# Two more chunks without their 27th gather: ScalarE fetches rows one by one

**Profile.** The page is one execution under the profiler, slowest core; times in us unless marked ns, Lnnn a source line. Parts: engine busy times, 40 slices in busy tenths (PEclk is TensorE's granted clock), DMA queues, the critical chain, the costliest instruction groups (busy, mean ns, idle before and its releaser), DMA issues.

```text
span 557.1 us, 11455 instructions
## 1 busy us (share of the span) xinstructions
PE 515.0 (92%) x2691; PEld 482.8 (87%) x2691; DVE 304.2 (55%) x802; ACT 263.5 (47%) x763; POOL 399.6 (72%) x427
## 2 busy tenths in 40 slices
PE   1778999899999989999999999999999998999997
PEld 0667989799899979989998899989889997999895
DVE  5786546455464645535465454545545464555765
ACT  5895535345353434444353444434444353454562
POOL 6777777777777777777777777777777777777700
PEclk9999999999999999999999999999999999999999
DMA  6884221121212112121211212121121211112200
GB/s 187 262 268 109 58 56 56 54 55 54 61 56 55 54 54 56 55 59 55 55 54 54 56 57 58 54 55 55 54 57 57 56 55 56 55 54 58 53 12 1
DMA packets 27878, 38.01 MB, mean 68 GB/s; under 512 B 15168, under 2 KB 17232, under 8 KB 27824
## 3 DMA queue, kind: packets, MB, share of 16 engines
q0 software_dynamic: 13536, 27.75, 17.4%
q1 hardware_dynamic: 9200, 9.32, 5.6%
q10 hardware_dynamic: 5088, 0.33, 0.6%
HBM read 37.35 MB, written 0.01 MB: 67 GB/s over the span
## 4 chain that ended last, share of the span: by engine, by line
PE 63%; DMA 16%; issue 9%; POOL 6%; ACT 2%; DVE 2%; ACTq 0%; POOLq 0%; SPq 0%; DVEq 0%
DMA rows<-in_tbl_dram,idx 12%; PE gram L301 8%; PE acc L286 7%; PE acc_x_turned L286 7%; PE acc_x_turned L271 6%; POOL rows L246 6%; PE acc L287 6%; PE acc L288 6%; PE acc_x_turned L287 6%; PE acc_x_turned L288 6%; DMA arena<-in_w_dram 3%; ACT w_high L513 1%; PE misc L331 1%; PE misc L346 1%; PE misc L342 1%
## 5 line engine op out<-in xcount | busy, mean ns | idle before, releaser
L246 POOL DMA_INDIRECT rows<-in_tbl_dram,idx x423 | 399.4, 944 | 130.9 <-issue 112.2
L525 ACT ACTIVATE arena<-gram 32x108 f32<-32x108 f32 x504 | 126.8, 252 | 69.9 <-PE gram L301 60.6
L656 DVE TENSOR_TENSOR arena<-gram,arena 32x108 f32<-32x108 f32 x504 | 133.4, 265 | 28.0 <-ACT arena L525 22.5
L634 DVE TENSOR_TENSOR x_split<-acc_x_turned,x_split 128x512 fp32r<-128x512 f32 (+1 forms) x112 | 75.2, 671 | 126.7 <-ACT x_split L504 125.5
L504 ACT CAST x_split<-acc_x_turned 128x512 fp32r<-128x512 f32 (+1 forms) x112 | 63.9, 571 | 115.5 <-PE acc_x_turned L271 108.8
L271 PE MATMUL acc_x_turned<-ident,rows 128*128 128x128 f32 x423 | 74.0, 280 | 36.2 <-DMA rows<-in_tbl_dram,idx 25.6
L271 PEld LDWEIGHTS acc_x_turned<-ident,rows 128*128 128x128 f32 x423 | 54.4, 141 | 55.2 <-DMA rows<-in_tbl_dram,idx 26.2
L286 PE MATMUL acc_x_turned<-w_high,x_split 128*128 128x512 f32 x216 | 98.9, 458 | 1.2 <-DVE x_split L634 1.2
L286 PE MATMUL acc<-w_high,x_split 128*128 128x512 f32 x216 | 98.4, 456 | 0.4 <-DVE x_split L634 0.4
L287 PE MATMUL acc_x_turned<-w_low,x_split 128*128 128x512 f32 x216 | 86.6, 401 | 0.0
L301 PE MATMUL gram<-x_split 128*128 128x256 f32 x504 | 86.2, 293 | 0.2 <-DVE w_low L648 0.2
(11 more groups left out here) (92 smaller groups left out, 376.5 us busy)
## 6 DMA issues: line engine op xcount, KB each, us to landing
fetched_rows<-in_tbl_dram SPq DMA_DIRECT2D x1152, 0.5 KB
arena<-in_w_dram SPq DMA_DIRECT2D x27, 256.0 KB, 3.5
rows<-in_tbl_dram,idx POOLq DMA_INDIRECT x423, 2.5
packed<-in_dense_ctx_dram ACTq DMA_DIRECT2D x64, 2.0 KB
arena<-in_w_tail_dram SPq DMA_DIRECT2D x2, 256.0 KB, 3.4
arena<-in_W_top_dram SPq DMA_DIRECT2D x2, 256.0 KB, 4.2
arena<-in_w_tail_dram SPq DMA_DIRECT2D x1, 224.0 KB
idx<-in_ids_dram ACTq DMA_DIRECT2D x14, 13.5 KB
```

Of the source, the lines that this page charges most:

```text
L246: nc.gpsimd.indirect_dma_start(rows[:, slot, :], None, t[f"tbl_{f}"], bass.IndirectOffsetOnAxis(ap=idx[par][:, f:f + 1], axis=0),).then_in ...
L525: nc.scalar.mul(d, banks[q % len(banks)][a:a + FP, :, 0, a:a + NF].rearrange("p t g -> p g t"), 0.5).then_inc(gram_half, 1)
L634: nc.vector.tensor_tensor(xs[par][:, 1, :, a:a + n], xt[:, 0:n, :].rearrange("p f s -> p s f"), xs[par][:, 0, :, a:a + n].bitcast(F32), AL ...
L656: ins = nc.vector.tensor_tensor(d, banks[q % len(banks)][a:a + FP, :, 1, a:a + NF].rearrange("p t g -> p g t"), d, ALU.add)
```

**Old kernel.**

| | before |
|---|---|
| median of 3 runs | 559.89 us (559.0 to 560.64) |
| the profiled execution, its own time | 558.94 us |
| its span in the profile | 557.1 us |
| PE busy | 515.0 us (92%) |
| POOL busy | 399.6 us (72%), 423 gathers |
| ACT busy | 263.5 us (47%) |
| DVE busy | 304.2 us (55%) |
| granted TensorE clock | 1.0 throughout |

**Reference program.**

```python
e = jnp.stack([tbl_0[ids[:, 0]], ..., tbl_26[ids[:, 26]]], axis=1)   # (2048, 27, 128)
interactions = jnp.einsum('bfd,bgd->bfg', e, e)
z = concatenate([e.reshape(B, -1), interactions[:, triu_i, triu_j]], axis=1)
h = jnp.concatenate([z, dense_ctx], axis=1)          # (2048, 3823)
h = jnp.maximum(h @ W_top1 + b_top1, 0.0)            # 512 wide
h = jnp.maximum(h @ W_top2 + b_top2, 0.0)            # 256 wide
y = h @ W_top3
```

**Patch.** Chunk 8's and chunk 14's 27th table are fetched row by row by ScalarE, each into a buffer of its own, with row numbers loaded into registers 16 at a time. SyncE takes chunk 13 instead of chunk 14. GpSimd so leaves out the 27th gather of eleven chunks instead of nine (421 gathers instead of 423). ScalarE issues its 256 DMAs from chunk 2 on, at the ends of the groups: 3, 3, 3, 4, 5, 0 and 4 of them in the seven groups of a chunk. The loop over chunks in ScalarE's program is unrolled for it.

```diff
-FETCH_CHUNKS = (3, 4, 6, 7, 9, 10, 12, 14, 15)
+FETCH_CHUNKS = (3, 4, 6, 7, 9, 10, 12, 13, 15)
+ACT_CHUNKS = (8, 14)
+IDS_BY_ACT = 16
+ROWS_IN_GROUP = (3, 3, 3, 4, 5, 0, 4)
...
+        fetched_by_act = sb("fetched_by_act", [P, len(ACT_CHUNKS), P])
...
             for c in range(2, NC):
-                gathers(c // 2, c % 2, but=(FETCHED,) if c in FETCH_CHUNKS else ())
+                gathers(c // 2, c % 2, but=(FETCHED,) if c in FETCH_CHUNKS + ACT_CHUNKS else ())
...
+                elif by_act(c, f):
+                    n = ACT_CHUNKS.index(c)
+                    pe.wait_ge(rows_by_act[n], 16 * P)
+                    source = fetched_by_act[:, n, :]
...
+            def fetches():
+
+                table = t[f"tbl_{FETCHED}"].rearrange("v d -> (v d)").bitcast(U8)
+                for n in range(len(ACT_CHUNKS)):
+                    for r in range(P):
+                        if r % IDS_BY_ACT == 0:
+                            if n == 0 and r == 0:
+                                act.wait_ge(offsets_done, 1)
+                            _, offsets = nc.values_load_multi_w_load_instructions(
+                                fetch_ids[FETCHES + n:FETCHES + n + 1, r:r + IDS_BY_ACT], engines=[mybir.EngineType.Activation],
+                                min_val=0, max_val=(t[f"tbl_{FETCHED}"].shape[0] - 1) * ROW_BYTES,
+                                skip_runtime_bounds_check_because="ids are row numbers of their tables")
+                        act.dma_start(fetched_by_act[r:r + 1, n, :].bitcast(U8),
+                                      table[bass.ds(offsets[r % IDS_BY_ACT], ROW_BYTES)].rearrange("(o b) -> o b", o=1)
+                                      ).then_inc(rows_by_act[n], 16)
+                        yield
...
                     if g == 6:
                         relu1(1 - par, c - 1)
+                    if not first:
+                        for _ in range(ROWS_IN_GROUP[g]):
+                            next(row_by_row, None)
...
-            with act.Fori(1, NC // 2 - 1) as m:
-                for par in range(2):
-                    chunk(m, par)
+            for c in range(2, NC - 2):
+                chunk(c // 2, c % 2)
```

More of the change, by code:

```diff
@@ L105, in mlp_tower @@
         fetched = sb("fetched_rows", [P, FETCH_BUFFERS, P])
-        fetch_ids = sb("fetch_ids", [FETCHES, P], t["ids"].dtype)
+        fetch_ids = sb("fetch_ids", [FETCHES + len(ACT_CHUNKS), P], t["ids"].dtype)
+        fetched_by_act = sb("fetched_by_act", [P, len(ACT_CHUNKS), P])
         idx = [sb(f"idx{i}", [P, NF], t["ids"].dtype) for i in range(2)]
@@ L130, in mlp_tower @@
         fetch_ids_in, offsets_done = sem("fetch_ids_in"), sem("offsets_done")
+        rows_by_act = [sem(f"rows_by_act{n}") for n in range(len(ACT_CHUNKS))]
         fetched_rows = [sem(f"fetched_rows{n}") for n in range(FETCHES)]
@@ L177, in by_sp, with by_act @@
             return f == FETCHED and c in FETCH_CHUNKS
+        def by_act(c, f):
+            return f == FETCHED and c in ACT_CHUNKS
         def gathers_of_slot(slot, c, f):
-            return sum(n % SLOTS == slot and not by_sp(n // NF, n % NF) for n in range(c * NF + f + 1))
+            return sum(n % SLOTS == slot and not (by_sp(n // NF, n % NF) or by_act(n // NF, n % NF)) for n in range(c * NF + f + 1))
         USES = 2 * NF // SLOTS
@@ L218, in _ @@
                     sp.dma_start(stage.rearrange("p (k n) -> p k n", n=H2), w2_tiles[k - NK]).then_inc(w_in[k % STAGE], 16)
-                if STAGE <= k < STAGE + FETCHES:
+                if STAGE <= k < STAGE + FETCHES + len(ACT_CHUNKS):
                     n = k - STAGE
-                    sp.dma_start(fetch_ids[n:n + 1, :], ids[FETCH_CHUNKS[n], :, FETCHED].rearrange("(o p) -> o p", o=1),
+                    sp.dma_start(fetch_ids[n:n + 1, :], ids[(FETCH_CHUNKS + ACT_CHUNKS)[n], :, FETCHED].rearrange("(o p) -> o p", o=1),
                                  allow_slow_non_contiguous=True).then_inc(fetch_ids_in, 16)
@@ L490, in _ @@
         def _(act):
+            def fetches():
[13 more added lines that the diff above has]
+                        yield
+            row_by_row = fetches()
             def load_ids(par, c):
@@ L752, in first_chunk @@
                     if g == NG - 1:
-                        dve.wait_ge(fetch_ids_in, 16 * FETCHES)
+                        dve.wait_ge(fetch_ids_in, 16 * (FETCHES + len(ACT_CHUNKS)))
                         nc.vector.tensor_scalar(fetch_ids[:, :], fetch_ids[:, :], ROW_BYTES, None, ALU.mult).then_inc(offsets_done, 1)
```

**Predicted.** GpSimd's gathers, 1.25 us each, were taken to bound the kernel, with TensorE close behind. From 559.9 us, two gathers fewer take 2.5 us and ScalarE's added work returns 0.4 us: 557.8 us, between 556.2 and 562.3 us.

**Effect.** New time over old: 0.9951, so close to no change.

The changed kernel takes 557.26 us (median of 7 runs, 556.66 to 558.71) against 559.89 us before (median of 7, 559.0 to 561.69). The ratio is 0.9951 with a 95% interval of 0.9936 to 0.9967, so 1.8 to 3.6 us were gained; 2 x 1.25 = 2.5 us had been forecast before costs.

The account below looks back on a forecast made before the run.

Parts of the forecast that it names:

- GpSimd sets the pace: Gathers on GpSimd, 1.25 us each with their gaps, set the kernel's time; two fewer take 2.5 us off.
- The 8.2 us a chunk in which ScalarE issues 22 rows are nearly absorbed: ScalarE's DMA issues, 0.37 us a row, fit beside 14.5 to 15.0 us of work in 33; pieces of three nearly vanish.
- A load of 16 row numbers costs TensorE half a microsecond each time: On ScalarE, an estimated 2 us load, 1.4 times a chunk, delays high parts; TensorE may lose about half a microsecond.
- The spare time covers the rest: GpSimd's lead of up to nine slots and TensorE's spare 1.4 us per 26-gather chunk absorb most; 0.4 us is lost.
- The way to a slower kernel: the pieces make TensorE the pace, 563 us: Pieces and register loads cost TensorE over 1.4 us a chunk; about 33.5 us over twelve chunks, about 563 us total.
- SyncE's fetch for chunk 13, which it took in place of chunk 14's, is in time: SyncE still makes nine fetches; chunk 13's, 0.37 us a row and about 48 us in all, should arrive in time.

**Why the prediction was right, and the terms that were off.**

The forecast was 557.8 us with a range of 556.2 to 562.3; the measured time is 557.26 us against 559.89 us. The main cause of the measured gain is that GpSimd issues two gathers fewer, in a kernel whose length is the number of gathers times a fixed 1.25 us, and some 30 us before the first and behind the start of the last. The number that shows it: with the two gathers merely left out, and nothing fetched by ScalarE in their place, the kernel took 557.54 us against 560.17 us, 2.6 us less; with five left out it took 553.47 us, 6.7 us less.

**GpSimd sets the pace.** Right. A gather is 0.944 us plus a gap of 0.30 us, in every kernel run, except where all nine slots are full and GpSimd waits for TensorE. In the kernel before no gap behind the first gather was longer. The proof is the proportion: 2.6 us for two gathers and 6.7 us for five, 1.3 us for each, with 5.2 to 7.2 us as the interval of the five. It also holds although GpSimd's busy share is 72% and TensorE's 92%. The busy shares point to the wrong engine: in the changed kernel 109.8 of GpSimd's 131.6 us of idle time are put down to issue, that is, to no other engine at all. The Trainium skill, "Perfetto Trace Analysis", section "Identifying the Most-Contended Engine", ranks engines by occupancy, while warning that TensorE's matmul busy share is a poor measure of how near it is to its limit. This trace departs from the ranking: the engine at 72% sets the time. TensorE's weight loads, which the same section recommends as a measure for it, were busy for 87% and would put TensorE first too.

**The 8.2 us a chunk in which ScalarE issues 22 rows are nearly absorbed.** Right. The sum had 0.4 us for what is not absorbed, a judgement and not worked out from a row. With all of ScalarE's fetches made and the two gathers kept as well, the kernel took 560.03 us against 560.17 us, ratio 1.0001 (0.9991 to 1.001): no loss was measured, and more than 0.6 us is excluded, while 0.4 us is not. That the forecast came within 0.6 us of the measured time owes something to luck, as the next two steps were mis-sized.

**A load of 16 row numbers costs TensorE half a microsecond each time.** This step was mis-sized. The load was put at 2 us, worked out from no row, and took 1.64 us; with 16 loads and half a microsecond each TensorE should have lost 8 us. In the changed kernel it waited 3.7 us between 100 and 520 us for split rows (rows that ScalarE has rounded to a high part and VectorE completed by a low part), and 3.35 us of that behind three of the loads alone: 1.11, 0.86 and 1.38 us, each time where the load fell into the piece of five rows at the end of a chunk's fifth group. There ScalarE's piece lasted 3.1 us, and ScalarE stood still for 2.4 us before its next high part. The other loads of the stretch cost TensorE nothing, so what counts is where a load falls. One reason can be seen in the trace: where activations stand ahead of a piece, its first rows are issued while they still run. That this is what spares the other loads wasn't tested.

**The spare time covers the rest.** Right in kind, over-sized. Lost time on one side came off the waiting on the other: with ScalarE's fetches made and no gather left out TensorE waited 4.3 us more for split rows and 5.1 us less for gathered ones than without the fetches. But the 1.4 us that TensorE was said to have spare in a chunk of 26 gathers came from one stretch of 33 us. With 26 gathers in every chunk from 2 on, and no fetches by ScalarE, it needed 31.7 us for a chunk and not 31.1, and had 0.8 us spare; it still waited 10.0 us for rows in 420 us.

**The way to a slower kernel: the pieces make TensorE the pace, 563 us.** It didn't happen, since the pieces are short. It is a real mechanism. With the same 22 rows a chunk issued in one piece ScalarE made no high part for 9.65 us, TensorE stood idle for 5.31 to 7.22 us in a chunk, and the kernel took 633.78 us against 560.02 us for the kernel before the change. The 563 us were also loosely summed: twelve chunks of 33.5 us, against the 393.9 us that the gathers of these chunks take at the prediction's own pace, make 557.4 + 8.1 = 565.5 us. And they counted idle time only, while TensorE's clock also fell behind such waits: the kernel's mean granted clock was 0.938.

**SyncE's fetch for chunk 13, which it took in place of chunk 14's, is in time.** Right: TensorE waited for none of SyncE's or ScalarE's rows in the changed kernel's trace; the idle time before its transposes of `fetched_rows` and `fetched_by_act` is nil.

**What to carry to other kernels.**

Look for the engine whose instructions stand at a constant distance with gaps that wait for nothing, and count its instructions; here that count times the distance gave all of the time but some 30 us, even at a busy share of 72% beside another of 92%. The time of work taken off it is gained in full as long as what takes it over fits, in pieces, into idle time of the new engine: 22 DMA issues a chunk in pieces of three to five cost less than 0.6 us, and in one piece they made the kernel 74 us slower than it was before the change. Put the longest item, here the load of row numbers, where the engine isn't awaited: the three of 16 that fell into the piece of five were the ones that TensorE felt. Before building a whole change, leave the work out (its gain) and do the new work without using it (its price): two kernels give both terms of the sum.

**What the runs showed of the hardware that I had not expected.**

ScalarE issued DMAs while earlier activations of its own program still ran. Issues started at 297.34, 297.67 and 297.99 us under activations that ran from 297.27 to 298.34 us; a row took 0.33 us from issue to issue, and a load of 16 row numbers into registers 1.64 us.

Two gathers were left out and the profiled span moved only 1.1 us, mainly because of a single stall of GpSimd near 48 us that differs from one profile to the next: none beyond the usual 0.30 us gap in the profile before and in the one with five gathers left out, 0.90 to 1.62 us in the five others. Up to there the kernels with two and with five gathers left out run the same program, and one had 1.05 us and the other none. Such a stall, and those that go with a granted clock of 0.91 to 0.94 in one execution, moved the last gather by up to 2.7 us, as much as the change itself. One profile each could not have settled this case; the medians of 7 and 12 runs did.

After TensorE had stood idle for 7.22 us its next matmuls took 0.80 and 0.63 us, where the same lines took 0.59 and 0.40 us before the wait, and its granted clock was 0.50 for the next 5.4 us. So a wait on TensorE cost more than its own length: in the kernel with the rows in one piece, 66 us more of waiting for split rows came with 19 us more of busy time for the same instructions. The full granted clock is 2.4 GHz; the stretches of that kernel from 100 to 540 us were granted 0.87 to 0.96 of it, a mix of that level and of 1.2 GHz.
